# Reordering a load queue, splitting the residual around a small subtraction, and spreading table work of the GpSimd engine

### What is the reference?

```python
def _L0_cond_ref(x, style, weights, biases, mod_w, mod_b):
    out = x
    for i, typ in enumerate(('same', 'upsample', 'same', 'downsample')):
        out = _layer(out, style, weights[i], biases[i], mod_w[i], mod_b[i], typ)
    return out

def _layer(x, style, w, b, mw, mb, typ):
    s = style @ mw.T + mb
    weight = SCALE * w * s[:, None, :, None]
    demod = lax.rsqrt(jnp.sum(weight * weight, axis=(2, 3)) + EPS)
    weight = weight * demod[:, :, None, None]
    ...

x = x + _L0_attn_ref(_L0_cond_ref(x, cond_512, ...), ...)   # long convolution along the row
x = x + _L0_ffn_ref(_L0_cond2_ref(x, cond_512, ...), ...)   # W_base, router, LoRA experts
```

### What does the change do?

On SyncE, the load of `xr` in the first half moves behind the gather of the same turn. On VectorE, the residual of three additions is parted anew: the first two stand ahead of the composed taps in turns that the code calls crowded, where only the first did; in the other turns the order stays. On GpSimd, `edge_lay` (eight small copies), the squares and the tap sums of the second half's tables are cut into pieces in turns of their own, and in turns with such work GpSimd first waits for its own last results. EDGE_TURN, STYLE_TURN and the stages of the edge work move by one turn.

```diff
-EDGE_TURN = {1: 5, 2: 25, 3: 36}
-STYLE_TURN = 15
+EDGE_TURN = {1: 5, 2: 24, 3: 35}
+STYLE_TURN = 16
...
-def edge_lay(nc, pool, sh, e):
-    pool.wait_ge(sh.edge_scaled, e + 1)
-    if e:
-        pool.wait_ge(sh.pe_edge, 4 * (e - 1) + 1)
+def edge_lay(nc, pool, sh, e, half):
+    if half == 0:
+        pool.wait_ge(sh.edge_scaled, e + 1)
+        if e:
+            pool.wait_ge(sh.pe_edge, 4 * (e - 1) + 1)
...
-    for n, (to, s, k, frm, i) in enumerate(edge_pairs()):
+    for n, (to, s, k, frm, i) in enumerate(edge_pairs()[4 * half:4 * half + 4]):
         ins = nc.gpsimd.tensor_copy(sh.xe[to, :, s, k], xg[frm, :, s, i])
-        if n < 7:
+        if n < 3 or half == 0:
             pool_link(pool, sh, ins)
...
@@ SyncE, body(i)
-                if first(i - 1):
-                    _, t = place(i - 1)
-                    if t:
-                        sp.wait_ge(x1_out, 32 * t)
-                    sp.dma_start(xr[:, :, :], d["x_row"][one(t), ...]).then_inc(xr_in, 16)
...   (the gather: wait for blur(i + 1) and vs_lo(i), then 4 DMAs to vm_ff)
+                if first(i - 1):
+                    _, t = place(i - 1)
+                    if t:
+                        sp.wait_ge(x1_out, 32 * t)
+                    sp.dma_start(xr[:, :, :], d["x_row"][one(t), ...]).then_inc(xr_in, 16)
                 if turn_is(i, -1):
                     later_loads()
...
@@ GpSimd, body(i)
-                for e in edges(i, 2):
-                    edge_lay(nc, pool, sh, e)
-                for e in edges(i, 3):
+                if any(edges(i, n) for n in (2, 3)) or 2 <= i <= 6:
+                    pool.wait_ge(v3_val, at(i))
+                    if second(i - 1):
+                        pool.wait_ge(xo_ready, place(i - 1)[1] + 1)
+                for half in range(2):
+                    for e in edges(i, 2 + half):
+                        edge_lay(nc, pool, sh, e, half)
+                for e in edges(i, 4):
                     edge_pads(nc, pool, sh, e)
+                if turn_is(i, 2):
+                    squares(1)
                 if turn_is(i, 3):
-                    squares(1)
+                    square_sums(1)
+                    mats_low(1)
                 if turn_is(i, 4):
-                    mats_low(1)
+                    square_sums_end(1)
                 if turn_is(i, 5):
                     tap_sums(1)
-                if turn_is(i, 7):
+                if turn_is(i, 6):
+                    tap_sums_end(1)
+                if turn_is(i, 9):
                     r_low(1)
...
@@ VectorE
-            def residual_tail(g):
+            def residual_begin(g):
                 ve.wait_ge(xr_in, 16 * (g + 1))
                 ve.wait_ge(s4_tail, at(g))
                 V.tensor_tensor(xr[:, :, 3 * P:H], ps_tail..., xr[:, :, 3 * P:H], ALU.add).then_inc(x1_tail, 1)
-
-            def residual(g):
                 ve.wait_ge(x1_tail, at(g))
                 ve.wait_ge(s4_both, at(g))
                 V.tensor_tensor(xr[:, :, :], ps_p..., xr[:, :, :], ALU.add).then_inc(x1_both, 1)
+
+            def residual_end(g):
                 ve.wait_ge(x1_both, at(g))
                 ve.wait_ge(s4_done, at(g))
                 V.tensor_tensor(xr[:, :, :], ps_q[:, :, :], xr[:, :, :], ALU.add).then_inc(x1_ready, 1)
...
                 if first(i - 1):
-                    residual_tail(i - 1)
+                    residual_begin(i - 1)
                     if crowded(i) and here(i + 2):
                         composed1(i + 2)
-                    residual(i - 1)
+                    residual_end(i - 1)
```

More of the change, by code:

```diff
@@ L236, in edge_pairs @@
             (HIGH, 0, slice(1, 6, 2), LOW, slice(0, 3)), (HIGH, 1, slice(1, 4, 2), LOW, slice(2, 4)))
-def edge_lay(nc, pool, sh, e):
-    pool.wait_ge(sh.edge_scaled, e + 1)
-    if e:
-        pool.wait_ge(sh.pe_edge, 4 * (e - 1) + 1)
+def edge_lay(nc, pool, sh, e, half):
[3 more added lines that the diff above has]
+            pool.wait_ge(sh.pe_edge, 4 * (e - 1) + 1)
     xg = sh.xg[:, :, :].rearrange("p b (s n) -> p b s n", s=2)
-    for n, (to, s, k, frm, i) in enumerate(edge_pairs()):
+    for n, (to, s, k, frm, i) in enumerate(edge_pairs()[4 * half:4 * half + 4]):
         ins = nc.gpsimd.tensor_copy(sh.xe[to, :, s, k], xg[frm, :, s, i])
-        if n < 7:
+        if n < 3 or half == 0:
             pool_link(pool, sh, ins)
-    ins.then_inc(sh.edge_laid, 1)
-    pool.wait_ge(sh.edge_laid, e + 1)
+    if half:
+        ins.then_inc(sh.edge_laid, 1)
+        pool.wait_ge(sh.edge_laid, e + 1)
 def edge_lay_first(nc, act, sh):
@@ L751, in body @@
                     sp.dma_start(xin[:, :, :], src[one(t), :, :, :].rearrange("t p b n -> (t p) b n")).then_inc(xin_in, 16)
-                if first(i - 1):
-                    _, t = place(i - 1)
-                    if t:
-                        sp.wait_ge(x1_out, 32 * t)
-                    sp.dma_start(xr[:, :, :], d["x_row"][one(t), :, :, :].rearrange("t p q n -> (t p) q n")).then_inc(xr_in, 16)
                 if second(i - 1):
@@ L777, in body @@
                                          vv[HALF[b], :, :].rearrange("p k c -> p (k c)")).then_inc(vm_in[b], 16)
+                if first(i - 1):
+                    _, t = place(i - 1)
+                    if t:
+                        sp.wait_ge(x1_out, 32 * t)
+                    sp.dma_start(xr[:, :, :], d["x_row"][one(t), :, :, :].rearrange("t p q n -> (t p) q n")).then_inc(xr_in, 16)
                 if turn_is(i, -1):
@@ L836, in squares, with square_sums, square_sums_end @@
                 G.tensor_tensor(wsq[:, c, :, :, :].rearrange("p l k o -> p (l k o)"), w, w, ALU.mult).then_inc(wsq_step, 1)
+            def square_sums(c):
                 pool.wait_ge(wsq_step, 2 * c + 1)
                 G.tensor_tensor(wsq[:, c, :, 0, :], wsq[:, c, :, 0, :], wsq[:, c, :, 1, :], ALU.add).then_inc(wsq_step, 1)
+            def square_sums_end(c):
                 pool.wait_ge(wsq_step, 2 * c + 2)
@@ L842, in squares, with summed @@
                 ins.then_inc(wsqT_ready, 1)
+            def summed(c):
+                return w1[LOW, c, :, :], wT[:, c, 2, :, :], wT[:, c, 3, :, :]
             def tap_sums(c):
                 pool.wait_ge(fold_in, 32)
-                srcs = (w1[LOW, c, :, :], wT[:, c, 2, :, :], wT[:, c, 3, :, :])
-                for l, s in enumerate(srcs):
+                for l, s in enumerate(summed(c)):
                     for h in range(2):
@@ L851, in tap_sums, with tap_sums_end @@
                 ins.then_inc(wsum_step, 1)
+            def tap_sums_end(c):
                 pool.wait_ge(wsum_step, 2 * c + 1)
-                for l, s in enumerate(srcs):
+                for l, s in enumerate(summed(c)):
                     for h in range(2):
@@ L867, in _ @@
             squares(0)
+            square_sums(0)
+            square_sums_end(0)
             blurred(G, pool, 0)
             tap_sums(0)
+            tap_sums_end(0)
             mats_low(0)
@@ L1648, in row_ends @@
                 for k, stage in enumerate((edge_ve0, edge_ve1, edge_ve2, edge_ve3)):
-                    for e in edges(i, 3 + k):
+                    for e in edges(i, 4 + k):
                         stage(nc, ve, sh, e, ps_late)
```

### What did one profiled run look like?

How to read it: one execution, slowest core, us unless ns; L and a number is a source line. 1 busy time by engine, 2 the same in 40 slices (tenths; PEclk the granted TensorE clock), 3 DMA queues, 4 the chain that set the end, 5 groups by cost and what they waited for, 6 DMA issues and landing times.

```text
span 1355.5 us, 22873 instructions
## 1 busy us (share of the span) xinstructions
PE 1299.4 (96%) x8127; PEld 1228.6 (91%) x8127; DVE 1046.6 (77%) x2442; ACT 793.0 (59%) x1625; POOL 802.7 (59%) x611
## 2 busy tenths in 40 slices
PE   3789999999899999999999999999999999999998
PEld 3688889989789998999999999999999999999998
DVE  7867778778777778877878888787787878787773
ACT  4577667777667786775554454554455455554440
POOL 6467876666567677665455554545555555545542
PEclk9789999999999999999999999999999999999999
DMA  3234444444355464455353342433425252433423
GB/s 128 76 106 130 129 130 134 131 129 131 104 150 140 131 135 130 131 141 140 88 126 107 92 136 76 128 102 108 121 82 147 76 147 82 129 100 109 119 81 89
DMA packets 86274, 158.20 MB, mean 117 GB/s; under 512 B 26633, under 2 KB 48402, under 8 KB 86034
## 3 DMA queue, kind: packets, MB, share of 16 engines
q1 hardware_dynamic: 84898, 154.79, 41.4%
q10 hardware_dynamic: 1264, 1.96, 0.4%
HBM read 93.79 MB, written 33.56 MB: 94 GB/s over the span
## 4 chain that ended last, share of the span: by engine, by line
PE 64%; DMA 12%; DVE 10%; ACT 6%; SPq 3%; issue 2%; POOL 2%; DVEq 0%; POOLq 0%; ACTq 0%
PE psum L1745 21%; PE psum L1747 21%; PE psum L1746 20%; DMA vm_f<-vv 7%; DMA x1d<-xr 4%; SPq L776 2%; DVE xr L1545 2%; DVE xr L1541 2%; ACT xin L1075 1%; ACT xs_h L1080 1%; SPq L731 1%; ACT c_h L1053 1%; DVE vm_l L1489 1%; DVE psum L1519 1%; DVE c_l L1473 1%
## 5 line engine op out<-in xcount | busy, mean ns | idle before, releaser
L1745 PE MATMUL psum<-wt_h,u_h 128*128 128x386 f32 (+1 forms) x760 | 260.9, 343 | 0.0
L1747 PE MATMUL psum<-wt_h,u_l 128*128 128x386 f32 (+1 forms) x760 | 257.9, 339 | 0.0
L1746 PE MATMUL psum<-wt_l,u_h 128*128 128x386 f32 (+1 forms) x760 | 257.6, 339 | 0.0
L1519 DVE STREAM_TRANSPOSE psum<-vbuf 32x256 f32<-32x256 f32 x480 | 218.8, 456 | 11.8 <-ACT vbuf L1112 0.7
L1495 DVE SCALAR_TENSOR_TENSOR a_l<-psum,tabs,a_h 128x512 fp32r<-128x512 f32 x128 | 95.9, 751 | 147.0 <-ACT a_h L1094 146.9
L892 POOL TENSOR_TENSOR vbuf<-vbuf 128x512 f32<-128x512 f32 x64 | 99.1, 1548 | 182.2 <-ACT vbuf L1126 182.2
L906 POOL TENSOR_TENSOR vm_f<-vm_f 128x512 f32<-128x512 f32 x64 | 82.6, 1291 | 196.6 <-DVE vm_l L1489 196.5
L1119 ACT ACTIVATE vbuf<-psum,tabs 128x512 f32<-128x512 f32 x128 | 105.1, 821 | 115.2 <-PE psum L1747 113.7
L1745 PE MATMUL psum<-a_h,vm_h 128*128 128x256 f32 x512 | 149.4, 292 | 4.9 <-ACT vbuf L1119 4.5
L1746 PE MATMUL psum<-a_l,vm_h 128*128 128x256 f32 x512 | 146.2, 286 | 0.0
L1747 PE MATMUL psum<-a_h,vm_l 128*128 128x256 f32 x512 | 145.8, 285 | 0.0
(11 more groups left out here) (309 smaller groups left out, 3822.3 us busy)
## 6 DMA issues: line engine op xcount, KB each, us to landing
vm_f<-vv SPq DMA_DIRECT2D x256, 112.0 KB, 4.8
xin<-in_x_ph_dram SPq DMA_DIRECT2D x32, 512.0 KB, 4.6
xr<-in_x_row_dram SPq DMA_DIRECT2D x32, 512.0 KB, 5.8
x1d<-xr SPq DMA_DIRECT2D x64, 256.0 KB, 3.3
xin<-x1d SPq DMA_DIRECT2D x32, 512.0 KB, 5.3
xr<-x1d SPq DMA_DIRECT2D x64, 256.0 KB, 5.8
xo<-in_b_base_dram SPq DMA_DIRECT2D x32, 512.0 KB, 5.7
out_dram<-xo SPq DMA_DIRECT2D x31, 512.0 KB, 2.9
```

The lines of the kernel that those rows point to most:

```text
L1519: ins = V.transpose(ps_x[to, :, :].rearrange("p b (k n) -> p b k n", n=P)[:, :, :, frm], v3[frm, :, :].rearrange("p b (k n) -> p b k n", n ...
L1745: nc.tensor.matmul(to, stat_h, mov_h, start=first_ and n == 0, stop=False, skip_group_check=True)
L1746: nc.tensor.matmul(to, stat_h, mov_l, start=False, stop=False, skip_group_check=True)
L1747: ins = nc.tensor.matmul(to, stat_l, mov_h, start=False, stop=end, skip_group_check=True)
```

### How fast was the old version?

| | before |
|---|---|
| median of 3 runs | 1361.01 us (1359.42 to 1364.55) |
| profiled execution | 1357.31 us, its span 1355.5 us |
| TensorE (PE) busy | 1299.4 us, 96% |
| VectorE (DVE) busy | 1046.6 us, 77% |
| ScalarE (ACT) busy | 793.0 us, 59% |
| GpSimd (POOL) busy | 802.7 us, 59% |
| granted clock | 0.992 |
| chain that ended last | PE 64%, DMA 12%, DVE 10%, ACT 6%, SyncE's queue 3% |

### What happened to the run time?

Run time went down by 1.7%.

The changed kernel takes 1338.18 us (median of 4 runs, 1337.61 to 1339.86), against 1362.2 us for the kernel before (4 runs). The ratio is 0.9826 with a 95% interval of 0.9804 to 0.9849: 24 us, or 1.7%, faster.

What follows compares the result with a forecast made beforehand. The prediction took TensorE to bound the kernel, with gains only in the first half: 8 us from the taps, 3 us from the rest, less 1 us for later rows, 10 us in all, so 1351 us, range 1339 to 1361 us.

Steps and rivals of the forecast that it cites:

- TensorE bounds the kernel: Whole kernel: TensorE is busy for 1299.4 of 1355.5 us and hardly pauses in the second half.
- only the first half gains: Between 60 and 660 us TensorE pauses for about 19 us, which can be won; the second half is left as is.
- 8 us for the composed taps: First half: an earlier gather removes most of TensorE's 11.0 us of pauses for the taps' low part, gaining 8 us.
- 3 us for all the rest: First half: part of the 8.0 us of pauses for ScalarE's results, the parted residual and GpSimd's cut-up tables gain 3 us.
- 1 us for rows that come later: The residual's rows, now loaded behind the gather, come later; 1 us is taken off the gain.
- bring the store forward: Crowded turns: parting the residual lets the store go one addition, 1.2 us, earlier, helping the same turns.
- a few tenths of a microsecond: GpSimd: cutting up its tables takes a few tenths of a microsecond of late low parts.
- The 1.9 us by which the gather is issued earlier in crowded turns: SyncE, crowded turn: the gather no longer waits for the store to land and the rows' load, going about 1.9 us earlier.
- the 512 KB: Ordinary turns: the gather goes 0.4 us earlier, with 512 KB less ahead of it in the queue.
- the way to a slower kernel: Rows land after VectorE wants them, losing 0.7 us in most of 32 turns: about 1373 us; chance of slower 0.13.

### Why was the prediction wrong?

The main cause of the measured outcome: the gather, four DMAs that bring the composed weights to ScalarE, no longer stands behind a 512 KB load (the rows of the residual) in SyncE's queue. Its median landing time fell from 4.3 to 2.9 us. With this reordering alone the kernel gained 13.2 us of the 24. The rest is the residual's second addition, put into idle time of VectorE (8.8 us alone, 5.5 us on top of the reordering), and GpSimd's table work in pieces and in other turns (nothing alone, about 5 us on top of both, where the intervals still overlap).

- That TensorE bounds the kernel and that only the first half gains was right. The second half took the same time.
- The step that failed is the sum: 8 us for the composed taps, 3 us for all the rest, less 1 us for rows that come later. Measured in the same order of parts, the reordering gave 13.2 us, the split residual and the pieces together 10.8 us, and nothing was lost. The largest miss is the term of 3 us.
- The 8 us for the taps came out nearly right, but in part by luck. Lateness of the gather was to reach TensorE through ScalarE, the taps' high part `c_h` and their low part `c_l`, and TensorE's pauses for `c_l` did fall from 11.0 to 2.2 us. With the reordering alone, though, they only fell to 6.5 us. It took the split residual as well to bring them to 2.7 us.
- The term of 3 us held the split residual, GpSimd's pieces, and what the gather frees besides the taps. The split gained 8.8 us alone (5.9 us in its trace), and its mechanism was wrong. It was to bring the store forward, but it gains 5.5 us also where the gather no longer waits for the store, and alone it left the gather's landing at 4.3 us. What it shortens is VectorE's way from `c_l` to `u_l` (the low part of the last convolution's result, which the row product reads), by one addition of 1.22 us, in six turns. The row that told this was there before: VectorE idle for 2.72 us ahead of `c_l`, with two additions behind it. The pieces were given a few tenths of a microsecond, and were worth about 5 us once the other two parts were in.
- The sum was drawn from part of TensorE's visible pauses: 19.0 of 22.4 us, and it let about half of those go. In fact 14.8 us of them went (22.4 to 7.6 us), 6.0 us of it in pauses for `vbuf`, the last convolution's result that ScalarE takes out of PSUM. Pauses don't show all of the lateness either. From turn 2 to the end of the first half, at the same granted clock, the trace is 19.1 us shorter, 14.9 us of it idle time of TensorE and 4.2 us busy time with the same matmuls. That this comes of the modelled ends of pipelined matmuls is likely, and was not tested. (Over the whole program the busy time falls by 5.5 us, but 2.0 us of that lie in the first 92 us, where the execution of the kernel before ran for some 20 us at the lower granted clock, 0.50, and the other for 14 us.) The lengths of turns show it whole: from turn 2 on, turns with side work took up to 18.7 us, others down to 15.4 us.
- The 1.9 us by which the gather is issued earlier in crowded turns was right as a time (4.6 us after the store's issue before, 2.7 us now), and worth nothing. A kernel that kept the wait for the store ahead of the gather, and moved only the load behind it, gained 15.3 us, as much as with the wait gone. A kernel that kept both the wait and one issue ahead, but only 32 of the 512 KB, gained 14.4 us. The prediction named the 512 KB in passing and gave them no price.
- The microsecond taken off for rows that come later did not show, nor did the way to a slower kernel. Behind the gather the rows land in 4.2 us instead of 5.8, and VectorE has no wait for them among its waits in the changed kernel.

On why a large transfer delays what is queued behind it, the Trainium skill, page "DMA: Bandwidth & Descriptors", section "Queues, rings and completion order", says that on each DMA engine the descriptors of a queue are consumed in the order in which they were queued. The median landings fit that, 4.3 us with the 512 KB ahead and 2.9 us without; they don't show the order on a single DMA engine.

Left open is whether the bytes or the packets of the large load hold the gather, and whether the load would do so from another queue. Left open is also why the moved turns of the style tables cost 2.6 us in turns 12 to 19 while SyncE's and VectorE's orders are the old ones.

### What carries over to other kernels?

Within one DMA queue, put the small transfer that an engine waits for ahead of the large one that has slack, and look at the landing time of each as well as its issue. Read the size of a gain from the lengths of the turns, long against short, and not only from the pauses of the busiest engine, which showed 14.9 of 19.1 us here. Where an engine idles in front of one operation and has others behind it that don't depend on it, move one of them into the gap.

### What was not expected of the hardware?

An earlier issue did not bring an earlier landing. In turn 18 the gather, issued 1.4 us behind the issue of a 512 KB load, reached ScalarE 6.3 us later; issued 2.8 us behind it, it was there within 3.7 us. Counted from the load's issue that is 7.6 us against at most 6.5 us. Both traces are of kernels that differ only in the wait for the store. With the earlier issue the last DMA of the gather landed 0.9 to 1.6 us later in four of five such turns. Standing behind the same load can't explain that alone, as the later issue stands behind it too. What the rows show besides is that with the earlier issue the store was still landing and the load itself took 6.7 us instead of 5.6. Which of the transfers held up which was not isolated by a run.
